# First attention: the causal mask of the second score product as a VectorE minimum

**Trace summary.** The page is one execution under the profiler, slowest core; times in us unless marked ns, Lnnn a source line. Parts: engine busy times, 40 slices in busy tenths (PEclk is TensorE's granted clock), DMA queues, the critical chain, the costliest instruction groups (busy, mean ns, idle before and its releaser), DMA issues.

```text
span 1852.2 us, 29762 instructions
## 1 busy us (share of the span) xinstructions
PE 1642.5 (89%) x9136; PEld 1099.2 (59%) x9137; DVE 1007.7 (54%) x2099; ACT 748.5 (40%) x1616; POOL 605.3 (33%) x632
## 2 busy tenths in 40 slices
PE   4888779778888999956999998999899999799996
PEld 3444445444546766733676766666576677577664
DVE  5654355446555633375666665666466666455334
ACT  4033224333342233314655564556455556222331
POOL 4001110111000167407544454445345451003772
PEclk9699899899988999977999999999899999889998
DMA  5123212312306123430221011111110111251335
GB/s 134 31 49 61 47 30 48 63 31 38 55 25 215 36 92 99 117 117 1 37 16 18 13 38 12 17 15 35 13 19 13 37 15 13 73 169 42 98 97 174
DMA packets 94295, 104.24 MB, mean 56 GB/s; under 512 B 53086, under 2 KB 80352, under 8 KB 92864
## 3 DMA queue, kind: packets, MB, share of 16 engines
q1 hardware_dynamic: 82912, 72.31, 18.2%
q0 software_dynamic: 11264, 30.43, 6.2%
HBM read 66.64 MB, written 19.01 MB: 46 GB/s over the span
## 4 chain that ended last, share of the span: by engine, by line
PE 58%; DMA 16%; DVE 12%; issue 6%; SPq 4%; POOL 3%; ACT 1%; DVEq 0%; POOLq 0%; ACTq 0%
PE PS L1616 10%; DMA rows<-rc 10%; PE PS L1652 7%; PE PS L1823 5%; PE PS L1572 4%; PE PS L1412 4%; PE PS L1559 4%; PE PS L1786 3%; DVE MXP L972 3%; PE PS L1432 3%; PE PS L1448 3%; DMA NB<-rows 3%; PE PS L1549 2%; DMA QS<-mh 2%; PE PS L1639 2%
## 5 line engine op out<-in xcount | busy, mean ns | idle before, releaser
L1270 DVE TENSOR_REDUCE mneg<-PS 128x1 f32<-128x128 f32 (+7 forms) x256 | 193.1, 755 | 229.6 <-PE PS L1826 227.0
L697 ACT ACTIVATE PT<-PS 128x1024 f32<-128x1024 f32 (+1 forms) x192 | 153.2, 811 | 268.9 <-PE PS L1436 169.5
L845 ACT ACTIVATE P<-PS,mneg 128x128 f32<-128x128 f32 (+7 forms) x256 | 189.9, 742 | 143.9 <-DVE mneg L1270 141.6
L1823 PE MATMUL PS<-KK,QH 128*128 128x512 f32 (+3 forms) x768 | 223.8, 400 | 20.4 <-issue 12.9
L972 DVE TENSOR_REDUCE MXP<-PS 128x4 f32<-128x512 f32 x288 | 189.4, 687 | 54.2 <-PE PS L1414 52.2
L1412 PE MATMUL PS<-KS,QS 128*128 128x512 f32 (+3 forms) x384 | 158.9, 470 | 38.2 <-DVE MXP L972 17.9
L583 POOL DMA_INDIRECT xs<-xrows,src_row x96 | 93.1, 970 | 293.7 <-DVE wS L1213 261.9
L1559 PE MATMUL PS<-ident,P 128*128 128x128 f32 x1152 | 179.1, 280 | 10.4 <-ACT P L845 7.2
L1823 PEld LDWEIGHTS PS<-KK,QH 128*128 128x128 f32 x768 | 128.2, 191 | 74.6 <-issue 56.5
L754 ACT ACTIVATE sg<-PS 128x176 f32<-128x176 f32 x160 | 50.8, 318 | 297.9 <-PE PS L1616 297.9
L1432 PE MATMUL PS<-QS,KS 128*128 128x512 f32 (+2 forms) x384 | 122.9, 410 | 41.6 <-DMA QS<-mh 41.6
(11 more groups left out here) (176 smaller groups left out, 2971.5 us busy)
## 6 DMA issues: line engine op xcount, KB each, us to landing
W<-in_w_dram SPq DMA_DIRECT2D x6, 2816.0 KB
QS<-QK SPq DMA_DIRECT2D x128, 64.0 KB, 2.4
KS<-QK SPq DMA_DIRECT2D x128, 64.0 KB, 2.3
yg<-yrows SPq DMA_DIRECT2D x32, 256.0 KB, 4.3
NB<-rows SPq DMA_DIRECT2D x128, 64.0 KB, 3.6
xrows<-XN SPq DMA_DIRECT2D x2, 2048.0 KB, 34.7
QS<-in_c_rows_dram POOLq DMA_DIRECT2D x32, 80.0 KB, 2.5
KS<-in_c_rows_dram POOLq DMA_DIRECT2D x32, 80.0 KB, 7.0
```

The costliest lines, as they stand in the source:

```text
L697: nc.scalar.activation(PT[:, s % 4, :, lo:QC], PS[:, 2 * (s % 2):2 * (s % 2) + 2, lo:QC], ACT.Exp, scale=0.25).then_inc(a0["probs"], 1)
L845: nc.scalar.activation(P1[:, s % 4, 0:unit_width(s)], scored, ACT.Exp, bias=mneg1[:, s % 4:s % 4 + 1], accum_out=sum1[:, j % 2, 2 * h + i: ...
L1270: nc.vector.reduce_max(mneg1[:, s % 4:s % 4 + 1], scored, AXX, negate=True).then_inc(a1["maxed"], 1)
L1823: nc.tensor.matmul(PS[:, bank, at:at + width], q[:, p, h, queries], k[:, b, k0:k0 + width], start=start, stop=(q is QL and bank != parts[- ...
```

**Timings so far.**

| | us |
|---|---|
| median of 3 runs | 1857.24 |
| profiled execution, its own time | 1853.89 |
| its span in the profile | 1852.2 |
| PE busy in the span | 1642.5 (89%) |
| DVE busy | 1007.7 (54%) |
| ACT busy | 748.5 (40%) |
| PE busy between 300 and 400 us, in the first attention | 80.00 of 100 |
| DVE busy there | 53.14 of 100 |
| ACT idle ahead of L697 until the mask product L1436 | 169.5 in 91 waits |
| PE and its weight loads idle ahead of L1412 until the row maxima L972 | 17.9 and 59.9 |

**Reference program.**

```python
scores = jnp.einsum('bhqd,bhkd->bhqk', q, k) / jnp.sqrt(jnp.float32(hd))
pos = jnp.arange(S)
rel = pos[None, :] - pos[:, None]
slopes = _alibi_slopes(H)
bias = slopes[:, None, None] * rel.astype(jnp.float32)
causal = jnp.where(rel > 0, -jnp.inf, 0.0).astype(jnp.float32)
scores = scores + (bias + causal)[None]
attn = jax.nn.softmax(scores, axis=-1)
out = jnp.einsum('bhqk,bhkd->bhqd', attn, v)
```

**Change tried.** The two mask products after the score product of a diagonal slot are gone. In their place DVE takes, in place in the two PSUM banks, the minimum of the 128x128 diagonal tile of both heads with a table of caps (+1e30 where a score is kept, -1e30 where it is masked). ACT's exponential of such a slot waits for the count of DVE's minimum and no longer for that of the scores. The minimum of slot s stands first in slot s of DVE's order: after the row maxima of slot s-1, ahead of everything else of slot s. The mask in front of the row maxima (L1414) stays. One wait at the start uses another semaphore for the same event (L555, L1066), and the table of caps is one small copy more at the start.

```diff
@@ -80,7 +80,7 @@
     i = np.arange(P)
     masks = np.zeros((P, 2, P), np.float32)
     masks[:, 0] = np.where(i[None, :] > i[:, None], MASKED, 0)
-    masks[:, 1] = np.where(i[:, None] > i[None, :], MASKED, 0)
+    masks[:, 1] = np.where(i[:, None] > i[None, :], MASKED, -MASKED)
 
     before = (i[:, None] < i[None, :]).astype(np.float32)
     e = np.arange(16, dtype=np.float32)
@@ -192,7 +192,8 @@
         rsi = sb("rsi", [P, 1, NT], I32)
         ident = sb("ident", [P, P])
         identb = sb("identb", [P, P], BF16)
-        masks = sb("masks", [P, 2, P], BF16)
+        masks = sb("masks", [P, P], BF16)
+        caps = sb("caps", [P, P])
         bqk = sb("bqk", [P, 4])
         cg = sb("cg", [P, 2, 1])
         before = sb("before", [P, P])
@@ -326,10 +327,11 @@
         out_done = sem("out_done")
         pool_ready = sem("pool_ready")
         LN = [{k: sem(f"ln{n}_{k}") for k in ("xn", "t", "xt")} for n in range(4)]
-        v_ready = sem("v_ready"); v_taken = sem("v_taken"); bo_added = sem("bo_added")
+        v_ready = sem("v_ready"); v_taken = sem("v_taken")
         cleared = sem("cleared")
         rows_in = [sem(f"rows_in{p}") for p in range(2)]
         a0 = {k: sem("a0_" + k) for k in (
+                  "capped",
             "scores", "probs", "pv", "max_scored", "max_taken", "maxed", "x_ready", "x_used", "hi_ready",
             "neg", "neg_hi", "evac", "staged", "w_in", "row0", "row1", "recip", "cg")}
         copied = [[sem(f"a0_copied{p}{h}") for h in range(4)] for p in range(2)]
@@ -388,6 +390,7 @@
         for i in range(MAXES):
             MAX_AT[7 + i * 16 // MAXES].append(i)
         SLOTS = [(qc, kt, pair) for qc, kt in UNITS for pair in range(2)]
+        DIAGONAL = [s for s, (qc, kt, pair) in enumerate(SLOTS) if kt * P >= qc * QC]
 
 
         @block.sync
@@ -552,7 +555,7 @@
 
             pool.wait_ge(w_in, 64)
             pool.wait_ge(LN[0]["xn"], NT)
-            nc.gpsimd.tensor_tensor(X[:], X[:], bob[:, None, :].to_broadcast([P, NT, D]), ALU.add).then_inc(bo_added, 1)
+            nc.gpsimd.tensor_tensor(X[:], X[:], bob[:, None, :].to_broadcast([P, NT, D]), ALU.add).then_inc(pool_ready, 1)
             pool.wait_ge(v_taken, NT // 2)
             pool.wait_ge(pool_ready, 2)
 
@@ -691,7 +694,10 @@
             def probs(n, s, wait_free):
                 qc, kt, pair = SLOTS[s]
                 lo = first_query(qc, kt)
-                act.wait_ge(a0["scores"], 24 * n + s + 1)
+                if s in DIAGONAL:
+                    act.wait_ge(a0["capped"], len(DIAGONAL) * n + (DIAGONAL.index(s) + 1))
+                else:
+                    act.wait_ge(a0["scores"], 24 * n + s + 1)
                 if wait_free:
                     act.wait_ge(a0["pv"], 24 * n + s - 3)
                 nc.scalar.activation(PT[:, s % 4, :, lo:QC], PS[:, 2 * (s % 2):2 * (s % 2) + 2, lo:QC], ACT.Exp,
@@ -913,7 +919,8 @@
                 dve.wait_ge(ident_in, 16)
                 dve.wait_ge(const_in, 80)
                 nc.vector.tensor_copy(identb[:], ident[:]).then_inc(consts_made, 1)
-                nc.vector.tensor_copy(masks[:], masksf[:]).then_inc(consts_made, 1)
+                nc.vector.tensor_copy(caps[:], masksf[:, 1, :])
+                nc.vector.tensor_copy(masks[:], masksf[:, 0, :]).then_inc(consts_made, 1)
                 link(nc.vector.memset(MX[:], 0.0))
                 nc.vector.memset(ones[:], 1.0)
                 nc.vector.memset(zeros[:], 0.0).then_inc(zero_made, 1)
@@ -1027,10 +1034,20 @@
                     norm_scale(range(8, 12))
                     norm_rows(LN[1], range(8, 12))
 
+            def cap(n, s):
+
+                qc, kt, _ = SLOTS[s]
+                lo = first_query(qc, kt)
+                here = PS[:, 2 * (s % 2):2 * (s % 2) + 2, lo:lo + P]
+                dve.wait_ge(a0["scores"], 24 * n + s + 1)
+                nc.vector.tensor_tensor(here, here, caps[:, None, :].to_broadcast([P, 2, P]), ALU.min).then_inc(a0["capped"], 1)
+
             def step(n, b, g1, kind):
                 if kind != 7:
                     pick(n + 1, 1 - b, g1)
                 for s in range(-1, 24):
+                    if s in DIAGONAL:
+                        cap(n, s)
                     use = X_AT.get(s)
                     if use in ORDERS[kind]:
                         if use[0] == "P":
@@ -1063,7 +1080,7 @@
             for i in range(MAXES):
                 row_max(0, 0, i)
             negate(0, "front", 0)
-            dve.wait_ge(bo_added, 1)
+            dve.wait_ge(pool_ready, 3)
             step(0, 0, 0, 0)
             with dve.Fori(0, 3) as k:
                 g = dve.snap(k + 1)
@@ -1411,7 +1428,7 @@
                     out = PS[:, 4 + i % 2, at * P:(at + blocks) * P]
                     last = nc.tensor.matmul(out, QS[:, par, h, qt * P:(qt + 1) * P], KS[:, par, h, k0 * P:(k0 + blocks) * P], start=True, stop=not diag)
                     if diag:
-                        last = nc.tensor.matmul(PS[:, 4 + i % 2, (at + blocks - 1) * P:(at + blocks) * P], identb[:], masks[:, 0, :], start=False, stop=True)
+                        last = nc.tensor.matmul(PS[:, 4 + i % 2, (at + blocks - 1) * P:(at + blocks) * P], identb[:], masks[:], start=False, stop=True)
                     at += blocks
                 last.then_inc(a0["max_scored"], 1)
 
@@ -1424,16 +1441,12 @@
             def scores(n, par, s):
                 qc, kt, pair = SLOTS[s]
                 lo = first_query(qc, kt)
-                diag = kt * P >= qc * QC
                 if not (isinstance(n, int) and n == 0 and s < 2):
                     pe.wait_ge(a0["probs"], 24 * n + s - 1)
                 for j in range(2):
                     h, bank = 2 * pair + j, 2 * (s % 2) + j
                     last = nc.tensor.matmul(PS[:, bank, wide(lo):QC], KS[:, par, h, kt * P:(kt + 1) * P], QS[:, par, h, qc * QC + wide(lo):(qc + 1) * QC],
-                                            start=True, stop=not diag)
-                if diag:
-                    for j in range(2):
-                        last = nc.tensor.matmul(PS[:, 2 * (s % 2) + j, lo:lo + P], identb[:], masks[:, 1, :], start=False, stop=True)
+                                            start=True, stop=True)
                 last.then_inc(a0["scores"], 1)
 
             def values(n, b, u):
@@ -1823,7 +1836,7 @@
                             nc.tensor.matmul(PS[:, bank, at:at + width], q[:, p, h, queries], k[:, b, k0:k0 + width], start=start,
                                              stop=(q is QL and bank != parts[-1][0]))
                     bank, at, _, width = parts[-1]
-                    nc.tensor.matmul(PS[:, bank, at + width - P:at + width], identb[:], masks[:, 0, :], start=False, stop=True).then_inc(a1["scores"], 1)
+                    nc.tensor.matmul(PS[:, bank, at + width - P:at + width], identb[:], masks[:], start=False, stop=True).then_inc(a1["scores"], 1)
 
                 def pair(n, p, b, kind, g):
                     first = kind == 0 and p == 0
```

**Effect.** Change in run time: -0.55%.

The changed kernel takes 1844.97 us (median of 4 runs, 1842.99 to 1849.45) against 1856.55 us (4 runs) of the kernel before: ratio 0.9945, interval 0.9922 to 0.9968. It is faster by 11.6 us where 9 us more were forecast. In a later batch, with 10 runs against 31, the same kernel came to 0.9972 (0.9938 to 1.0006), 6.8 us less, which doesn't exclude no difference. Single runs of one kernel differ by some 20 us there.

The account below looks back on a forecast made before the run. No engine was taken as full: steps end through VectorE's row maxima, transpose and DMA, with operand DMA mid-step. A 1.5 us loss in seven steps (+10.5) and 1.5 gained in the eighth gave +9: 1866 us, 1856 to 1876 in 8 of 10.

Parts of the forecast that it names:

- Late slots: First attention, late diagonal slots: minima of slots 18, 20, 22 between back-to-back reductions cost 1.2 us, products save 0.6; loss 0.6 us a step.
- Serial end: End of each of seven steps: slot 23's minimum, hop, exponential and last value products precede the transpose in series; loss 1.2 us.
- Early slots: First attention, early diagonal slots: next operands start sooner, minima delaying slots 2 to 7 vanish in PE's KS wait; gain 0.3 us a step.
- Last step: Eighth step of the first attention: it has no row maxima, so it gains about 1.5 us.
- The rival named beside the forecast: Diagonal slots: PE limits, VectorE's pauses absorb minima, 128 pairs at 0.15 us outweigh the serial end; 1846 us; faster by over 0.2%: 0.16.

**Why the prediction was wrong.**

It forecast +9 us (1866, 1856 to 1876). Measured were -11.6 us (ratio 0.9945, 4 runs each) and, in a later measurement with 10 runs against 31, -6.8 us (0.9972, 0.9938 to 1.0006). A diagonal slot is one whose block lies on the diagonal; the late ones are slots 16 to 23 of the 24 in a step, and each of the first seven steps ends with row maxima on VectorE, their joins (the reductions that combine them) and their transpose on TensorE.

- **Late slots, the step that failed.** The prediction said that the minima of slots 18, 20 and 22 stand between reductions that run back to back and cost 1.2 us a step, against 0.6 us of products saved: a loss of 0.6. Measured from slot 16 to slot 23: 16.21 us before, 15.74 after, each the same to 0.02 us in the first seven steps. With the mask products put back beside the minima it was 16.21 again. So the minima cost 0.00 there, though each takes 426 ns as estimated (420), and the products cost 0.47. VectorE has pauses behind such runs of reductions: four of them back to back were followed by 1.90 us of idle time, and with the minima among and behind them that pause was 1.38 us and the next operation as early as before. Slot 22's minimum, with no pause behind it, costs 0.17 us behind slot 23. Net -0.30 us a step instead of +0.6: 6 us of the miss over seven steps.
- **Serial end, right in size.** Forecast was 1.2 us a step, since the minimum of slot 23 stands behind the joins and the exponential and the last value products follow it ahead of the transpose. Joins to transpose went from 0.78 to 2.00 us: 1.22.
- **A term that was missing.** The transpose is followed by two small transfers of the negated maxima, on which the next step's slot 0 waits. The later transpose moves GpSimd's writes of position rows from 0.20 to 0.55 us behind their issue. Then 6 to 8 of GpSimd's 16 KB packets, up to 2.4 us long, start ahead of the last small packet instead of 12 to 15. The Trainium skill says (DMA: Bandwidth & Descriptors, section on queues, rings and completion order) that each DMA engine takes turns between the queues at the grain of a packet; the trace agrees, in that large packets issued later on another queue start ahead of small ones, and the last small one starts after 5 us, 3 us and 2 us as 12 to 15, 6 to 8 and none of the large ones are ahead. Over 24 steps each, the four profiles of kernels with a minimum in slot 23 have a mean of 7.97 us from transpose to slot 0, four without it 9.17: -1.2 us, where single steps range from 4.2 to 10.9. Up to slot 8 some 0.3 us of that is lost again (16.14 against 15.82). With the minimum in slot 23 alone and products in the 15 other diagonal slots, where seven times 1.2 us would make a ratio of 1.0045, the kernel took 1.0011 of the time before (0.9978 to 1.0043).
- **Early slots.** Forecast was a gain of 0.3 us a step. Slot 0 to slot 8 takes 15.8 to 16.3 us with the change and 15.6 to 15.9 without: nothing, within what transfers and the granted clock move it.
- **Last step.** Forecast -1.5 us; 33.1 and 34.6 us against 34.6 and 34.7: about -0.8, with executions of other kernels from 31.7 to 34.9.
- **The rival named beside the forecast** was 1846 us, from 128 pairs of products at 0.15 us each against the serial end. The first measurement came to 1845, about 1 us from it, but only in part by its way: the pauses did take up the minima, while a pair of products is worth 0.07 us in the late slots (0.47 over seven) and nothing that the profiles show in the early ones, and the serial end was about paid back. That the number fits so well is luck.

The main cause of the measured outcome, as far as shown: taking the mask products of the late diagonal slots off TensorE wins 0.47 us a step, and VectorE takes the minima in its pauses for almost nothing. With minima in slots 16 to 22 alone and mask products in the other diagonal slots the kernel took 0.9952 of the time before (0.9923 to 0.998), clear of 1. The one real cost, 1.22 us of serial end, is about paid back by shorter waits for transfers. Grouped afterwards, the times point the same way. The five comparisons in which slots 16 to 22 have minima and no products gave 0.9914, 0.9902, 0.9952, 0.9945 and 0.9972 (mean 0.9937); the four in which they keep the products 1.0011, 0.9977, 0.9977 and, unchanged, 1.0011 (mean 0.9994).

What stays open is the size. The stretches above add up, for seven steps, to 7 x (-0.30 + 1.22) = +6.4 us, 6 x (-1.2 + 0.3) = -5.4 us, -0.8 us for the last step: about 0, where the times say -12 to -7 us. So of the 21 us between the forecast and the first measurement they explain about 9. Nor do whole first attentions show it in the ten profiles taken of these kernels and their variants: from first to last slot they take 464.4 us in the mean of the five with minima and no products in slots 16 to 22 (460.9 to 470.5), and 464.5 us in the five others (458.5 to 467.3). The granted clock isn't the missing gain, since the changed kernel is at the lower of its two levels for 92 and 96 us of the first attention against 72 and 71 before. Behind the first attention the code is untouched and its duration differs between executions (1298 and 1305 us in two of the kernel before, 1300 and 1297 us in two of the changed one), so single profiles can't place the rest. The direct pair meant to settle it, products put back beside the minima against the changed kernel (0.9977 and 0.9972, each within 0.0035), didn't separate them.

**What to carry to other kernels.**

An operation added to an engine in a coupled stretch has to be priced at the slot's period, not by the engine's own row of work: if the period is set by the other engine's products, 0.4 us in a pause is free and 0.07 us off the other engine isn't. The operation that does cost is the one that comes into series with the chain between two stages; the places to look for are one ahead of the work that the next stage waits for, which no run tried, or none in that slot: with slot 23's products kept and minima in the 15 others the ratio was 0.9914 against 0.9945 and 0.9972 with all 16, intervals that still meet. And ask of every delay on such a chain which other transfers start from the same event, since who is first on the DMA engines can return as much as the delay took, and moving a collision away from one wait can put it into the next.

**What the runs showed of the hardware that was not expected.**

- In slots 8 to 16 of 60 steps, each microsecond in which TensorE's granted clock stood at 1.2 instead of 2.4 GHz lengthened the stretch by 0.43 us: it took 18.9 us with none of them and 21.6 us with 6.2.
- Two transfers of 16 KB in 64 packets of 512 bytes reach their reader 2.88 us after the issue when nothing large is ahead, and after 7.5 to 9.6 us when another queue's 16 KB packets were issued 0.2 us later: the later issue doesn't stay behind.
- In the kernel before, the last small packet starts 4.9 to 5.7 us after the issue, and the waiting product starts only at 7.6 to 9.5. The Trainium skill says (the same page and section) that a transfer's semaphore increment lands only after every earlier write of that DMA engine, across its queues. With no large packet ahead the gap is 0.9 us; with large ones in flight it is 1.9 to 4.6 in the kernel before and 2.6 to 4.7 in the two profiles of the changed one. That agrees; no run here isolates it.
- Executions of one kernel on one chip differ by up to 27 us, at mean granted clocks of 0.93 to 0.94 in the profiles. The second attention's score products, whose code is the same in all kernels, span 725 to 755 us in these ten profiles.
